# Second and third layer norm of a small vision transformer, worked in two halves of 128 columns instead of one piece of 256

## What was changed

For norms 1 and 2 every step of the chain is cut into two halves of 128 columns, `HALVES = (slice(0, 128), slice(128, 256))`, and the two halves use different PSUM banks: the centred values `HCS` lie in banks 7 and 2 (norm 1) or 0 and 2 (norm 2), the variances `VS` in banks 0 and 1, or 1 and 3. Each half has its own semaphore step, so that the next engine can take the first half while the second is still being worked on. Thresholds of later waits are raised to match (`s_x`, `s_hc`, `s_rs`, `s_sq`, `s_yg`). ScalarE's order in a norm becomes: square, square, logarithm, logarithm, exponential, exponential. `yG` is written in two halves. In the code for the halves ScalarE no longer waits for `s_blk` ahead of the logarithm. The matmuls of `keep_clock` move to banks that are free, and between centring and variance of norm 1 there is one where there were two. Norms 0 and 3 stay whole.

```diff
+        HALVES = (slice(0, P), slice(P, HALF))
+        HCS, VS = {1: (7, 2), 2: (0, 2)}, {1: (0, 1), 2: (1, 3)}
 # ScalarE
+            def deviation_halves(k):
+                done = 2 * k - 1
+                for h, cols in enumerate(HALVES):
+                    act.wait_ge(s_hc, done + h + 1)
+                    sc.activation(sq[k][:, cols], B[HCS[k][h]][:, cols], ACT.Square).then_inc(s_sq, 1)
+                for h, cols in enumerate(HALVES):
+                    act.wait_ge(s_var, done + h + 1)
+                    sc.activation(lv[k][:, cols], B[VS[k][h]][:, cols], ACT.Ln, bias=eps[:, 0:1]).then_inc(s_lv, 1)
+                for h, cols in enumerate(HALVES):
+                    act.wait_ge(s_lv, done + h + 1)
+                    sc.activation(rs[k][:, cols], lv[k][:, cols], ACT.Exp, scale=-0.5).then_inc(s_rs, 1)
-            deviation(1)
+            deviation_halves(1)
...
-            deviation(2)
+            deviation_halves(2)
 # VectorE
+            def normal_halves(k):
+                for h, cols in enumerate(HALVES):
+                    dve.wait_ge(s_hc, 2 * k + h)
+                    dve.wait_ge(s_rs, 2 * k + h)
+                    ve.tensor_tensor(xC[k][:, cols], B[HCS[k][h]][:, cols], rs[k][:, cols], ALU.mult).then_inc(s_x, 1)
-            normal(1)
+            normal_halves(1)
...
-            ve.tensor_tensor(yG[:, :], B[6][:, 0:HALF], gateB[:, :], ALU.mult).then_inc(s_yg, 1)
+            for cols in HALVES:
+                ve.tensor_tensor(yG[:, cols], B[6][:, cols], gateB[:, cols], ALU.mult).then_inc(s_yg, 1)
...
-            normal(2)
+            normal_halves(2)
 # TensorE, norm 1
-            keep_clock(2, 2)
+            keep_clock(4, 2)
             pe.wait_ge(s_h, 2)
-            mm(B[7][:, 0:HALF], lhsT=centre[:, :], rhs=hT[1][:, :], start=True, stop=True).then_inc(s_hc, 1)
-            keep_clock(2, 2)
-            pe.wait_ge(s_sq, 2)
-            mm(B[0][:, 0:HALF], lhsT=mean64[:, :], rhs=sq[1][:, :], start=True, stop=True).then_inc(s_var, 1)
+            for h, cols in enumerate(HALVES):
+                mm(B[HCS[1][h]][:, cols], lhsT=centre[:, :], rhs=hT[1][:, cols], start=True, stop=True).then_inc(s_hc, 1)
+            keep_clock(4, 1)
+            for h, cols in enumerate(HALVES):
+                pe.wait_ge(s_sq, h + 2)
+                mm(B[VS[1][h]][:, cols], lhsT=mean64[:, :], rhs=sq[1][:, cols], start=True, stop=True).then_inc(s_var, 1)
...
-            keep_clock(2, 3)
+            keep_clock(4, 3)
 # TensorE, norm 2
-            mm(B[0][:, 0:HALF], lhsT=centre[:, :], rhs=resT[:, :], start=True, stop=False)
-            pe.wait_ge(s_yg, 1)
-            mm(B[0][:, 0:HALF], lhsT=centre[:, :], rhs=yG[:, :], start=False, stop=True).then_inc(s_hc, 1)
+            for h, cols in enumerate(HALVES):
+                mm(B[HCS[2][h]][:, cols], lhsT=centre[:, :], rhs=resT[:, cols], start=True, stop=False)
+            for h, cols in enumerate(HALVES):
+                pe.wait_ge(s_yg, h + 1)
+                mm(B[HCS[2][h]][:, cols], lhsT=centre[:, :], rhs=yG[:, cols], start=False, stop=True).then_inc(s_hc, 1)
...
-            keep_clock(2, 1)
-            pe.wait_ge(s_sq, 3)
-            mm(B[1][:, 0:HALF], lhsT=mean64[:, :], rhs=sq[2][:, :], start=True, stop=True).then_inc(s_var, 1)
+            keep_clock(5, 1)
+            for h, cols in enumerate(HALVES):
+                pe.wait_ge(s_sq, h + 4)
+                mm(B[VS[2][h]][:, cols], lhsT=mean64[:, :], rhs=sq[2][:, cols], start=True, stop=True).then_inc(s_var, 1)
```

More of the change, by code:

```diff
@@ L320, in _ @@
             pool.wait_ge(s_h, 2)
-            pool.wait_ge(s_x, 2)
+            pool.wait_ge(s_x, 3)
             gp.tensor_tensor(resT[:, :], hT[1][:, :], xC[1][:, :], ALU.add).then_inc(s_res, 1)
@@ L325, in _ @@
             gp.tensor_scalar(bar[:, :, :], earlier8, -2e-38, None, ALU.mult).then_inc(s_bar, 1)
-            pool.wait_ge(s_yg, 1)
+            pool.wait_ge(s_yg, 2)
             pool.wait_ge(s_res, 1)
             gp.tensor_tensor(hT[2][:, :], resT[:, :], yG[:, :], ALU.add).then_inc(s_h2, 1)
-            pool.wait_ge(s_x, 4)
+            pool.wait_ge(s_x, 6)
             pool.wait_ge(s_h2, 1)
@@ L343, in deviation @@
             def deviation(k):
-                HC, V = ((B[1], B[2]), (B[7], B[0]), (B[0], B[1]), (B[6], B[1]))[k]
-                act.wait_ge(s_hc, k + 1)
+                HC, V = ((B[1], B[2]), (B[6], B[1]))[k // 3]
+                done = 0 if k == 0 else 5
+                act.wait_ge(s_hc, done + 1)
                 if k == 3:
@@ L352, in deviation @@
                 act.wait_ge(s_blk, 4)
-                act.wait_ge(s_var, k + 1)
+                act.wait_ge(s_var, done + 1)
                 sc.activation(lv[k][:, :], V[:, 0:HALF], ACT.Ln, bias=eps[:, 0:1]).then_inc(s_lv, 1)
-                act.wait_ge(s_lv, k + 1)
+                act.wait_ge(s_lv, done + 1)
                 sc.activation(rs[k][:, :], lv[k][:, :], ACT.Exp, scale=-0.5).then_inc(s_rs, 1)
+            def deviation_halves(k):
[9 more added lines that the diff above has]
+                    sc.activation(rs[k][:, cols], lv[k][:, cols], ACT.Exp, scale=-0.5).then_inc(s_rs, 1)
             act.wait_ge(s_posh, 1)
@@ L484, in _, with normal @@
             hot(3)
[L486 to L491, removed]
+            def normal():
+                dve.wait_ge(s_hc, 1)
+                dve.wait_ge(s_rs, 1)
+                ve.tensor_tensor(xC[0][:, :], B[1][:, 0:HALF], rs[0][:, :], ALU.mult).then_inc(s_x, 1)
+            def normal_halves(k):
[3 more added lines that the diff above has]
+                    ve.tensor_tensor(xC[k][:, cols], B[HCS[k][h]][:, cols], rs[k][:, cols], ALU.mult).then_inc(s_x, 1)
             dve.wait_ge(s_g, 1)
@@ L495, in _ @@
             ve.tensor_copy(G[:, 1:HEADS:2, :], B[5][:, 0:256].rearrange("p (q c) -> p q c", c=D)).then_inc(s_g_ev, 1)
-            normal(0)
+            normal()
             for c in range(2):
@@ L633, in _ @@
                 ins.then_inc(s_ctx, 1)
-            dve.wait_ge(s_hc, 4)
+            dve.wait_ge(s_hc, 6)
             dve.wait_ge(s_boc_ev, 1)
-            dve.wait_ge(s_rs, 4)
+            dve.wait_ge(s_rs, 6)
             ve.scalar_tensor_tensor(xC[3][:, :], B[6][:, 0:HALF], bo_col[:, 1:2], rs[3][:, :], ALU.add, ALU.mult).then_inc(s_x, 1)
@@ L848, in _ @@
             ins.then_inc(s_boc, 1)
-            keep_clock(2, 3)
+            keep_clock(4, 3)
             pe.wait_ge(s_edge, 1)
-            pe.wait_ge(s_x, 2)
+            pe.wait_ge(s_x, 3)
             for c in range(2):
@@ L892, in _ @@
             keep_clock(4, 4)
-            pe.wait_ge(s_x, 3)
+            pe.wait_ge(s_x, 5)
             pe.wait_ge(s_kb_ev, 1)
@@ L984, in _ @@
             keep_clock(3, 2)
-            pe.wait_ge(s_sq, 4)
+            pe.wait_ge(s_sq, 6)
             mm(B[1][:, 0:HALF], lhsT=mean64[:, :], rhs=sq[3][:, :], start=True, stop=True).then_inc(s_var, 1)
@@ L988, in _ @@
             pe.wait_ge(s_rwb, 3)
-            pe.wait_ge(s_x, 4)
+            pe.wait_ge(s_x, 6)
             for j in range(2):
```

## What the kernel has to compute

```
h = patch_embedding(x)                     # 8 images, 64 tokens each, 64 features
h = h + attention0(layernorm(h))           # norm 0
h = h + gated_ffn(layernorm(h))            # norm 1: the "second norm"
h = h + attention1(layernorm(h))           # norm 2: the "third norm"
h = h + moe(layernorm(h))                  # norm 3

def layernorm(x, eps=1e-5):
    return (x - mean(x)) / sqrt(var(x) + eps)       # over the 64 features

# inside the network h = h + f(layernorm(h)), f itself adds its input for gated_ffn and moe
# gated_ffn: only the 31 tokens of an image with the largest router weight get an FFN output,
#            times that weight; the others get 0
```

## Where the time went without the edit

| what | value |
|---|---|
| median of 3 runs | 72.43 us (72.35 to 72.58) |
| the profiled execution's own time | 72.43 us |
| span of the profiled execution | 70.6 us |
| TensorE matmul busy | 62.7 us (89%), 830 records |
| TensorE weight loads busy | 38.7 us (55%), 830 records |
| VectorE busy | 41.8 us (59%), 108 instructions |
| ScalarE busy | 29.2 us (41%), 63 instructions |
| GpSimd busy | 13.5 us (19%), 32 instructions |
| granted TensorE clock | 1.00 throughout |
| DMA | 4.07 MB, nearly all in the first fifth of the span |

### Profiler output for the unedited kernel

One profiled execution on the slowest core, in us unless ns is written; L12 is line 12 of the kernel. 1 busy time (PEld: TensorE's weight loads), 2 busy tenths in 40 slices (PEclk: granted clock), 3 DMA queues, 4 the chain that ended last, 5 costly groups with the idle time before them and its releaser, 6 DMA issues.

```text
span 70.6 us, 1972 instructions
## 1 busy us (share of the span) xinstructions
PE 62.7 (89%) x830; PEld 38.7 (55%) x830; DVE 41.8 (59%) x108; ACT 29.2 (41%) x63; POOL 13.5 (19%) x32
## 2 busy tenths in 40 slices
PE   3996996999999999998979996979999978999940
PEld 1330563778798577364424575458695327664910
DVE  2491099675699992824961537989673015756830
ACT  0340103413678833257852515158703374863030
POOL 6800096000000990076304000000000004000000
PEclk9999999999999999999999999999999999999999
DMA  0799999910000000000000000000000000000003
GB/s 1 176 382 389 381 244 264 271 64 0 0 9 0 0 0 9 0 0 5 0 0 0 0 0 9 0 0 9 0 0 9 5 0 0 0 0 0 0 0 74
DMA packets 2389, 4.07 MB, mean 58 GB/s; under 512 B 779, under 2 KB 1229, under 8 KB 2381
## 3 DMA queue, kind: packets, MB, share of 16 engines
q1 hardware_dynamic: 1568, 3.49, 16.5%
q10 hardware_dynamic: 781, 0.46, 2.2%
q0 software_dynamic: 32, 0.00, 0.0%
HBM read 3.82 MB, written 0.13 MB: 56 GB/s over the span
## 4 chain that ended last, share of the span: by engine, by line
PE 66%; DMA 9%; DVE 7%; ACT 6%; issue 3%; POOL 3%; DVEq 0%; ACTq 0%; POOLq 0%
DMA Xt<-in_x_dram 9%; PE psum L693 9%; PE psum L687 6%; POOL WoS L297 3%; PE psum L703 3%; PE psum L914 3%; PE psum L899 3%; PE psum L945 3%; PE psum L795 3%; PE psum L997 3%; PE psum L746 3%; ACT E L377 2%; PE psum L1037 2%; PE psum L722 2%; PE psum L859 2%
## 5 line engine op out<-in xcount | busy, mean ns | idle before, releaser
L693 PE MATMUL psum<-warm 128*128 128x512 bf16 x54 | 17.4, 437 | 1.2 <-DVE warm L462 1.2
L693 PEld LDWEIGHTS psum<-warm 128*128 128x128 bf16 x54 | 5.3, 108 | 7.0 <-issue 3.6
L297 POOL TENSOR_TENSOR WoS<-pack_attn,top 128x256 f32<-128x256 f32 x5 | 3.1, 649 | 11.0 <-DVE top L517 11.0
L475 DVE TENSOR_TENSOR onehot<-idb,iota 128x2048 bf16<-128x2048 bf16 x4 | 4.8, 1242 | 0.0
L332 POOL TENSOR_TENSOR resT<-hT,xC 128x256 f32<-128x256 f32 x1 | 0.7, 724 | 20.7 <-DVE xC L637 20.7
L411 ACT ACTIVATE E<-E 128x512 f32<-128x512 f32 x4 | 2.5, 630 | 3.4 <-DVE E L608 3.4
L354 ACT ACTIVATE lv<-psum,eps 128x256 f32<-128x256 f32 x4 | 1.9, 475 | 3.5 <-PE psum L735 0.9
L606 DVE TENSOR_REDUCE top<-psum 128x8 f32<-128x512 f32 x4 | 2.7, 685 | 0.6 <-PE psum L914 0.6
L914 PE MATMUL psum<-kT,qT 9*64 9x64 f32 x128 | 2.1, 231 | 1.1 <-DVE qT L594 0.7
L440 ACT ACTIVATE ge<-psum,pack_moe 128x512 f32<-128x512 f32 x4 | 2.5, 688 | 1.2 <-PE psum L997 1.2
L779 PE MATMUL psum<-top,pack_ident 128*128 128x256 f32 x12 | 2.9, 388 | 0.0
(11 more groups left out here) (202 smaller groups left out, 131.9 us busy)
## 6 DMA issues: line engine op xcount, KB each, us to landing
Xt<-in_x_dram SPq DMA_DIRECT2D x1, 1024.0 KB, 6.3
Xt<-in_x_dram SPq DMA_DIRECT2D x1, 512.0 KB, 7.5
pack_both<-in_both_dram SPq DMA_DIRECT2D x2, 240.2 KB, 8.6
pack_moe<-in_moe_dram SPq DMA_DIRECT2D x1, 450.0 KB, 9.3
pack_mid<-in_mid_dram SPq DMA_DIRECT2D x1, 327.5 KB, 9.2
pack_attn<-in_attn_dram SPq DMA_DIRECT2D x1, 288.0 KB, 7.8
pack_expert<-in_expert_dram SPq DMA_DIRECT2D x2, 130.0 KB, 9.0
pack_wp<-in_wp_dram ACTq DMA_DIRECT2D x1, 192.0 KB, 5.8
```

What stands on the lines that cost most here:

```text
L297: gp.tensor_tensor(WoS[:, s, 4 * u:4 * u + 4, :].rearrange("p (b n) d -> p b n d", b=2), bc(WoT[:, 2 * u:2 * u + 2, :], 1, 2), bc(top0[:, ...
L475: ve.tensor_tensor(onehot[:, 16 * k:16 * k + 16, :], bc(idb[:, k, :], 1, 16), iota16[:, :, :], ALU.is_equal).then_inc(s_hot, 1)
L693: mm(B[bank][:, :], lhsT=warm[:, 0:P], rhs=warm[:, :], start=True, stop=True)
```

## A guess before measuring

The prediction took the chain of waits between engines, one working at a time in norms 1 and 2, as the bound. 72.43 - 0.48 (norm 1) - 0.39 (norm 2) - 0.20 (stall) = 71.36 us; 8-in-10 range 71.05 to 71.95.

## Timing with the edit

New time over old: 0.9861, so faster.

| | before | after |
|---|---|---|
| median, us (runs) | 72.47 (72.35 to 72.58) | 71.45 (71.40 to 71.55) |
| after / before, 95% interval | | 0.9861 [0.9841, 0.9881] |
| profiled execution, us | 72.43 | 71.47 |
| its span, us | 70.6 | 69.6 |
| granted clock over the span | 1.0 | 1.0 |

What follows compares the result with a forecast made beforehand.

Steps and rivals of the forecast that it cites:

- Norm 1: Centring to L853: halves overlap across TensorE, ScalarE and VectorE, so L853 comes 0.48 us earlier.
- Norm 2: `yG` to the start of L899: halves overlap, but products wait for `kbias` on VectorE; 0.39 us won.
- The step with the warm matmul: Norm 2, between centring and variance: the warm matmul holds TensorE, delaying the first variance half by 0.2 us.
- The stall: Second block of scores: TensorE's 0.45 us wait for its program goes, worth 0.20 us, bounds 0 and 0.26.
- the count of 18 records: TensorE's program ahead of the scores: 18 more records make the program load be asked for some 2 us sooner.
- The sum: Whole kernel: both norms and the stall together take 72.43 us to 71.36 us.
- The stall stays: Rival, second block of scores: the program load still stops TensorE, time 71.56 us; chance 0.22.
- Halves don't overlap: Rival, ScalarE and VectorE in both norms: each half waits for the one before; 72.1 or 71.9 us; chance 0.12.
- The fetch takes the wait's place: Rival, behind norm 1: the indirect fetch lands late and holds TensorE, losing 0.48; 71.84 us; chance 0.06.
- Weight loads of the extra passes not hidden: Rival, centring and variance on TensorE: twelve exposed loads make the kernel slower, 72.9 or 72.7 us; chance 0.06.

Runs made afterwards that it cites:

- e8: The changed kernel with the edits of e5 and e6, plus norm 1's `bo_col` copy behind the product and one warm matmul less there; 70.91 us, ratio to before 0.9771.
- e6: The changed kernel with `kbias` in another bank, copied behind norm 2's product, its wait moved to the queries, one warm matmul less; ratio to before 0.9824.
- e5: The changed kernel without the one warm matmul between centring and variance of norm 2; ratio to before 0.9846.
- e3: The kernel before, nothing halved, with 18 useless TensorE records (nine loads, nine matmuls) added where TensorE waits for `yG`; ratio to before 0.9958.
- e1: The changed kernel with norm 2 whole, so only norm 1 in halves; ratio to before 0.9911.
- e2: The changed kernel with norm 1 whole, so only norm 2 in halves; ratio to before 0.9892.
- e4: The changed kernel with `yG` written in one instruction instead of two halves; ratio to before 0.9871.
- e9: The changed kernel with unequal pieces, cut at column 64 instead of 128; 73.53 us in a single execution, not read because the clock was lowered early on.

## Afterwards

### Why the prediction was right

**Norm 1, 0.48 predicted, 0.48 found.** Each step came out: the first square was to start 0.52 behind the centring and did after 0.53; the variance 0.32 sooner, and it was 0.31; the end of the exponentials 0.46 sooner, and it was 0.48; the copy of `bo_col` 0.32 sooner, and it was 0.30; L853 0.48 sooner, and L879, which answers to it, was. That the copy then holds the product was argued there; e8 shows it, with 0.15. The change also drops ScalarE's wait for `s_blk`, which the prediction priced at 0.07, and no run puts that wait back alone. In after it can explain nothing: the products there stand behind `bo_col` and `kbias`, which hang on TensorE, and not on ScalarE's logarithm. In e6 and e8, where they follow the exponentials, it may be part of the gain.

**Norm 2, 0.39 predicted, 0.37 found.** The step with the warm matmul was the weak one. It was to let the variance start 1.40 behind `yG`, and it started at 1.42; e5 shows that the warm matmul is what held it, and that this cost 0.12 at the end of the norm. That `kbias` then sets the product and ScalarE's gain is not all used is shown by e6. `kbias` came 2.66 behind `yG` where 2.60 was forecast; the products ended 0.87 behind it where 0.90 was forecast, so that only about 0.02 of the 0.06 was left at the end of the norm. (In the working, 0.39 - 0.16 is 0.23 and not 0.22; the hundredth changes nothing.)

**The stall, 0.20 predicted, 0.23 found.** The reading of an idle stretch with no releaser as a load of the program, and the count of 18 records, were the boldest part. e3 shows it with the records alone, and e1 shows the edge moving by as many records as were added. The load was to be asked for some 2 us sooner, while L899 runs; against the scores it started 2.86 sooner, and L928, which answers to L899, was running. What was mis-sized is the price, by 0.03, inside its bounds of 0 and 0.26. That it came so close is in part luck: 0.20 was a choice between the bounds, and with the shorter transfer of e1 VectorE didn't wait at all. Why e1's transfer was shorter stays open.

**The sum**, 1.07, against 1.09 in the stretches. e1, e2 and e3 give 0.71, 0.62 and 0.24; the first two together less the third are 1.09 again, so nothing was lost between the parts. The forecast is nearer than its parts, since the 0.02 too much for norm 2 and the 0.03 too little for the stall nearly cancel.

**The rivals.** *The stall stays* fell in after; in e1 it did stay, and cost nothing. *Halves don't overlap* fell: two squares take 0.50, two logarithms 0.62, two exponentials 0.51, where each alone was priced at 0.28, 0.37 and 0.31; on VectorE two products take 0.49. A fixed cost per instruction is there: two halves of the exponential take 0.51 where the whole took 0.42, two halves of the product 0.49 where the whole took 0.42. The Trainium skill ("VectorE: DVE Perf Modes", The TRN2 errata) says that operations which read SBUF, as the exponential does, pay a fixed cost for each instruction, and here the trace agrees. But the second half starts some 0.20 behind the first, though each lasts 0.28 or more, and the earlier start of the engine behind is worth more than the cost. *The fetch takes the wait's place* fell: no idle time ahead of L711. *Weight loads of the extra passes not hidden* fell as well: the four passes, each with its own weights, take 0.71, just the 0.49 + 0.22 of the sum, so the loads are hidden. The sentence of the Trainium skill that spoke for this rival ("TensorE: Matmul & The Clock Gate", The mechanism), by which a load overlaps matmuls only when the row group differs, doesn't hold for these passes of 128 rows and 128 columns. (The same section also names a background weight buffer as a way to load early; the trace is in line with that.)

### What to carry to other kernels

Where a chain of short dependent steps goes back and forth between engines, two halves in separate banks win about the first half's lead at every hand-over (here 0.4 to 0.5 us of 3.5 to 4), as long as the extra passes and instructions overlap; unequal pieces, tried once, gave half of that back. Whether the halves need banks of their own was not tested. Once it is split, look at what stands in each engine's queue ahead of the step that is now early: three small things in the way (a copy, a bias, a warm matmul) held another 0.5 us. And where the profile shows an idle stretch that nothing releases, look for a load on the instruction queue, and count how many records a change puts ahead of it, and which waits it moves, before giving its gain to anything else.

### What was not expected of the hardware

Nine useless loads and matmuls made the kernel 0.24 us faster. In both traces with a stop TensorE went on 1.27 to 1.28 us after the end of the load. When the load is asked for is only partly read from these runs. With 0 or 6 records more ahead of the scores it started 0.95 and 0.92 us behind the end of the wait for `qT`; with 12 to 18 more it started 0.60 to 0.81 behind the start of the key matmuls (in e2, e3, e4, e5, e9 and after), which is 1.8 to 2.1 ahead of the scores. But the number of records alone doesn't place it: e6 has 16 more, as e5 has, and its load started 0.81 ahead of the key matmuls; in e8, which has 12 more, it started 0.47 ahead. Those are the two kernels in which a wait moved from the keys to the queries. What decides it stays open. A kernel with such a stop can lose it by an edit that only adds records ahead of it, and two edits can differ by 0.23 us through that alone. And the beginning of the work moved by up to 0.6 us between the profiled executions (first weight load of the embedding at 6.93 in e5, 7.53 in e8, with input transfers of 6.11 and 6.70 us), more than any single part of this change is worth; only the stretches behind it can be compared to a hundredth.
